# Reordering the tokens' stage on GpSimd and VectorE in an alignment and feed-forward kernel

### What does this kernel compute?

```python
def _pairwise_euclidean(a, b):
    aa = jnp.sum(a * a, axis=-1)[:, None]
    bb = jnp.sum(b * b, axis=-1)[None, :]
    ab = a @ b.T
    return jnp.sqrt(jnp.maximum(aa + bb - 2.0 * ab, 0.0))
...
def _align_one(small, large):
    D = _pairwise_euclidean(small, large)
    R = _dtw_cost(D)
    i_idx, j_idx, valid = _backtrack(R, T_small, T_large)
    contrib = small[i_idx] * valid[:, None].astype(small.dtype)
    expanded = jnp.zeros((T_large, d), dtype=small.dtype).at[j_idx].add(contrib)
...
x = x + _L0_xattn_ref(ctx_1024, _layernorm(x, axis=-1))
x = x + _L0_ffn_ref(_layernorm(x, axis=-1), w1, b1, w2, b2)
```

### What was edited?

E is cleared in slots 0 to 6 and 32 to 39 only. Two memsets go behind the lengths. On GpSimd the lengths of load k stand ahead of the spread parts of load k+2. On VectorE the reciprocals of load 1 stand straight behind the statistics of load 3, `distances` is cut into its product and its addition, and the first masks go from the middle of the statistics to behind the addition of load 1. The counts that others wait for are moved by one.

```diff
@@ -451,16 +451,15 @@
             nc.gpsimd.memset(bcarry[:, :], 0.0).then_inc(slot_const, 1)
             nc.gpsimd.memset(order_back[:, W:W + 1], -1.0).then_inc(slot_const, 1)
 
-            nc.gpsimd.memset(E[:, :, :], 0.0).then_inc(pool_const, 1)
+            nc.gpsimd.memset(E[:, 0:CH - 1, :], 0.0).then_inc(pool_const, 1)
+            nc.gpsimd.memset(E[:, HR:SLOTS, :], 0.0).then_inc(pool_const, 1)
             nc.gpsimd.memset(ident_bf[:, :], 0.0).then_inc(pool_const, 1)
             for i, shift in enumerate(SHIFTS):
                 nc.gpsimd.memset(shifts[:, i:i + 1], shift).then_inc(shifts_made, 1)
-            pool.wait_ge(pool_const, 2)
+            pool.wait_ge(pool_const, 3)
             nc.gpsimd.memset(bass.AP(E, HR * EW, [[SLOTS * EW, P], [CH, 4], [TW + 1, NC]]), BIG).then_inc(pool_const, 1)
             nc.gpsimd.affine_select(out=ident_bf[:, :], in_=ident_bf[:, :], compare_op=ALU.not_equal, fill=1.0,
                                     base=0, pattern=[[-1, P]], channel_multiplier=1).then_inc(pool_const, 1)
-            nc.gpsimd.memset(b2_rows[:, :], 0.0).then_inc(pool_const, 1)
-            nc.gpsimd.memset(ones[:, :], 1.0).then_inc(pool_const, 1)
 
             def spread_of(k):
                 us = slice(UL * k, UL * k + UL)
@@ -504,13 +503,15 @@
 
             pool.wait_ge(ctx_split, 1)
             nc.gpsimd.tensor_tensor(S_r1[:, :, :], S[:, :, :], S_hi[:, :, :], ALU.subtract).then_inc(ctx_rest, 1)
-            for k in range(LOADS - 1):
-                spread_of(k)
-            token_lengths(0)
-            spread_of(LOADS - 1)
-            token_lengths(1)
-            token_lengths(2)
+            spread_of(0)
+            spread_of(1)
+            for k in range(LOADS - 2):
+                token_lengths(k)
+                spread_of(k + 2)
+            token_lengths(LOADS - 2)
             token_lengths(LOADS - 1)
+            nc.gpsimd.memset(b2_rows[:, :], 0.0).then_inc(pool_const, 1)
+            nc.gpsimd.memset(ones[:, :], 1.0).then_inc(pool_const, 1)
 
             pool.wait_ge(prefilled, 16 * QUADS)
             for g in range(NG - 1):
@@ -529,7 +530,7 @@
                 act.wait_ge(prods_made, made)
                 if hs is None:
                     nc.scalar.activation(norms[:, k, :, :, :], norms[:, k, :, :, :], ACT.Relu).then_inc(clamped, 1)
-                act.wait_ge(pool_const, 3)
+                act.wait_ge(pool_const, 4)
                 for e in range(2):
                     if hs is None:
                         act.wait_ge(clamped, k + 1)
@@ -630,7 +631,7 @@
             nc.scalar.activation(b1_q[:, :], b1_q[:, :], ACT.Relu, bias=shifts[:, 1:2], scale=-1.0).then_inc(b_shift, 1)
             nc.scalar.activation(b2_q[:, :], b2_q[:, :], ACT.Relu, bias=shifts[:, 1:2], scale=-1.0).then_inc(b_shift, 1)
             act.wait_ge(b_shift, 4)
-            act.wait_ge(pool_const, 5)
+            act.wait_ge(pool_const, 6)
             nc.scalar.activation(b1_s[:, :], b1_q[:, :], ACT.Identity, bias=shifts[:, 3:4],
                                  scale=-ACT_ONE / W_ONE).then_inc(b_clip, 1)
             nc.scalar.activation(b2_rows[0:1, :], b2_q[0:1, :], ACT.Identity, bias=shifts[0:1, 4:5],
@@ -827,10 +828,12 @@
                 nc.vector.transpose(turned_back[:, k % 2, :, :, :].rearrange("p e u i -> p (e u i)"),
                                     dist_banks[k][:, :, :].rearrange("p a b -> p (a b)")).then_inc(prods_made, 1)
 
-            def distances(k):
+            def scaled(k):
                 v.wait_ge(prods_made, 3 * k + 1)
                 nc.vector.tensor_tensor(flat(norms[:, k, :, :, :]), flat(turned_back[:, k % 2, :, :, :]), scale_by(k),
                                         ALU.mult).then_inc(prods_made, 1)
+
+            def lengthened(k):
                 v.wait_ge(prods_made, 3 * k + 2)
                 v.wait_ge(lengths_made, 2 * k + 2)
                 nc.vector.tensor_tensor(flat(norms[:, k, :, :, :]), flat(norms[:, k, :, :, :]), flat(lengths[:, k % 2, :, :, :]),
@@ -923,23 +926,23 @@
                     moments(k, j)
 
             load_moments(0)
-            for j in range(B // 2):
-                moments(1, j)
-            first_masks()
-            for j in range(B // 2, UL):
-                moments(1, j)
+            load_moments(1)
             load_moments(2)
             scales(0)
             load_moments(3)
+            scales(1)
             turned(0)
-            scales(1)
-            distances(0)
+            scaled(0)
+            lengthened(0)
             turned(1)
             scales(2)
-            distances(1)
+            scaled(1)
+            lengthened(1)
+            first_masks()
             turned(2)
+            scaled(2)
             scales(3)
-            distances(2)
+            lengthened(2)
             last_distances(0)
             last_distances(1)
             order_masks()
@@ -1287,7 +1290,7 @@
             dots(3)
 
 
-            pe.wait_ge(pool_const, 4)
+            pe.wait_ge(pool_const, 5)
             pe.wait_ge(w_clip, 2)
             for n in range(NH):
                 if n >= 2:
@@ -1383,7 +1386,7 @@
                 if n0:
                     mm.then_inc(y_done, 1)
 
-            pe.wait_ge(pool_const, 6)
+            pe.wait_ge(pool_const, 7)
             pe.wait_ge(b_clip, 2)
             pe.wait_ge(wT_copied, NH)
             pe.wait_ge(prods_made, 3 * (LOADS - 1) + 8)
```

### What did one profiled run look like?

How to read it: one execution, slowest core, us unless ns; L and a number is a source line. 1 busy time by engine, 2 the same in 40 slices (tenths; PEclk the granted TensorE clock), 3 DMA queues, 4 the chain that set the end, 5 groups by cost and what they waited for, 6 DMA issues and landing times.

```text
span 177.0 us, 3519 instructions
## 1 busy us (share of the span) xinstructions
PE 115.9 (65%) x1123; PEld 79.8 (45%) x1123; DVE 152.1 (86%) x732; ACT 107.8 (61%) x203; POOL 40.5 (23%) x101
## 2 busy tenths in 40 slices
PE   6999970000028698000007979999999999999991
PEld 6798960000015473000002435655666666666680
DVE  4899968999999999999999479998898999896361
ACT  3687676699998010053150089878777777878720
POOL 7964896000000000000000000014050413222250
PEclk9999996555555556755555799999999999999999
DMA  5997008400009950020203422005454637282948
GB/s 147 355 349 224 6 0 335 171 0 0 2 4 312 344 175 0 0 74 2 74 3 131 65 41 33 0 0 63 59 62 58 72 52 83 40 98 25 114 50 191
DMA packets 19554, 16.88 MB, mean 95 GB/s; under 512 B 5712, under 2 KB 19152, under 8 KB 19408
## 3 DMA queue, kind: packets, MB, share of 16 engines
q1 hardware_dynamic: 14288, 12.69, 22.5%
q0 software_dynamic: 3808, 3.67, 17.1%
q10 hardware_dynamic: 1440, 0.30, 0.8%
HBM read 7.48 MB, written 9.18 MB: 94 GB/s over the span
## 4 chain that ended last, share of the span: by engine, by line
DVE 40%; PE 38%; POOL 7%; DMA 6%; ACT 3%; issue 2%; SPq 2%; POOLq 0%; DVEq 0%; ACTq 0%
PE y L1381 14%; PE h L1362 9%; DMA X<-in_x_dram 6%; DVE R L913 6%; DVE Y L1139 5%; PE t L1362 5%; PE h L1403 3%; DVE A L885 3%; DVE carry L903 3%; DVE M L904 3%; DVE enter L1122 3%; PE e L1321 3%; POOL lengths L499 3%; DVE bcarry L1121 3%; SPq L356 2%
## 5 line engine op out<-in xcount | busy, mean ns | idle before, releaser
L520 POOL DMA_DIRECT2D out_dram<-E x14 | 17.0, 1217 | 125.7 <-DVE E L1108 125.7
L1381 PE MATMUL y<-w2T,XT 128*128 128x256 bf16 x240 | 35.8, 273 | 0.0
L1381 PEld LDWEIGHTS y<-w2T,XT 128*128 128x128 bf16 x240 | 23.3, 98 | 14.0 <-DVE XT L1052 0.3
L694 ACT ACTIVATE h_int<-h,b_s 128x512 int16<-128x512 f32 x37 | 25.3, 686 | 4.9 <-PE h L1362 4.3
L1403 PE MATMUL h<-w1T 128*128 128x512 bf16 x21 | 8.0, 546 | 23.8 <-DVE enter L1122 23.8
L1362 PE MATMUL h<-M,w1T 128*128 128x512 bf16 x74 | 21.9, 380 | 0.8 <-ACT M L687 0.7
L1301 PE MATMUL t<-ident_bf,w_raw 128*128 128x128 bf16 x32 | 4.6, 311 | 26.9 <-ACT w_raw L628 25.2
L1098 DVE TENSOR_SCALAR XT<-h_int 128x1024 bf16<-128x1024 int16 x28 | 12.1, 440 | 8.2 <-ACT h_int L694 8.2
L1301 PEld LDWEIGHTS t<-ident_bf,w_raw 128*128 128x128 bf16 x32 | 3.1, 147 | 28.4 <-issue 25.5
L1403 PEld LDWEIGHTS h<-w1T 128*128 128x128 bf16 x21 | 2.5, 130 | 28.5 <-DVE enter L1122 24.6
L694 ACT ACTIVATE h_int<-t,b_s 128x512 int16<-128x512 f32 x19 | 13.0, 686 | 3.4 <-PE t L1362 3.2
(11 more groups left out here) (239 smaller groups left out, 304.8 us busy)
## 6 DMA issues: line engine op xcount, KB each, us to landing
X<-in_x_dram SPq DMA_DIRECT2D x8, 512.0 KB, 9.0
out_dram<-E POOLq DMA_DIRECT2D x14, 256.0 KB, 4.3
w_raw<-in_L_ffn_w_dram SPq DMA_DIRECT2D x2, 1024.0 KB, 5.9
out_dram<-b_s SPq DMA_DIRECT2D x2, 1024.0 KB, 5.9
out_dram<-b_s SPq DMA_DIRECT2D x2, 768.0 KB, 9.5
S<-in_ctx_dram SPq DMA_DIRECT2D x1, 512.0 KB, 4.0
out_dram<-E SPq DMA_DIRECT2D x4, 128.0 KB, 3.2
path_dram<-A SPq DMA_DIRECT2D x3, 160.0 KB, 1.8
```

What stands on the lines that cost most here:

```text
L520: nc.gpsimd.dma_start(tiles_out[:, b:b + 2, quad_of(g, 2 * h), :], res[:, g % 2, 2 * h:2 * h + 2, :], accum_op=ALU.add).then_inc(out_store ...
L694: nc.scalar.activation(h_int[:, g % 2, n, :], hidden_banks[i % 3][:, :], ACT.Identity, bias=b1_s[:, n:n + 1], scale=1.0 / W_ONE).then_inc( ...
L1381: mm = nc.tensor.matmul(results(g, t, t + 1)[:, 0, :], hq[:, g % 2, n, t * P:t * P + P], w2T[:, n, :], start=(n == 0 and not bias), stop=( ...
```

### How long did it take before?

| what | us |
|---|---|
| time before, median of 3 (range) | 178.85 (178.79 to 178.98) |
| the profiled execution's own time | 178.78 |
| span of the profile | 177.0 |
| VectorE busy in the whole span | 152.1 |
| first mask operations on VectorE | 10.90 to 12.45 |
| GpSimd's last lengths end | 29.57 |
| VectorE's last reciprocal starts | 25.97 |
| VectorE idle, waiting for lengths, load 1; load 3 | 1.45; 0.58 |
| time warp starts (transposes out of E) | 32.83 |

### Did it help?

Run time went up by 0.51%.

The changed kernel took 179.84 us (median of 5 runs, 179.66 to 180.14), the kernel before 178.91 us (5 runs, 178.79 to 179.15). The ratio is 1.0051, 95% interval 1.0038 to 1.0065: slower by 0.93 us. The profiled execution took 179.84 us with a span of 178.0 us, against 177.0 us.

The account below looks back on a forecast made before the run. The prediction took the stage to end on VectorE's last additions, which wait for GpSimd's lengths of load 3. Adding +0.3 us for reciprocal order and +0.4 for blocking gave 179.5 us, between 178.6 and 180.5.

Parts of the forecast that it names:

- GpSimd's work after 16.7 us only changes its order and gives nothing: GpSimd after 16.8 us: the same operations in another order, so the sum of its work gains nothing.
- The last reciprocal comes at 27.3 to 27.8 us: VectorE, carrying the masks with most idle time gone: last reciprocal at about 27.3 to 27.8 us, against 25.97 before.
- the term of +0.3 us for the late reciprocal: Lengths of load 3 on GpSimd, after the last reciprocal: end at 29.6 to 30.2 us against 29.57; +0.3 us.
- the 0.58 us of idle time ahead of VectorE's addition on the last lengths: VectorE's wait for GpSimd's lengths of load 3 before the addition at 29.67 us; counted among idle time mostly gone.
- The shorter clearing lets GpSimd's subtraction block VectorE's first additions: Kernel start: the 2.13 us subtraction moves from 8.22 to about 6.5 us, possibly blocking VectorE's two-input additions from 6.62 us.
- The term of 0.4 us for what is not hidden: Kernel start: if blocked, context and statistics start up to 2 us later; slack hides most, perhaps 0.4 us remains.
- More meetings of the two engines in the stretch after 16.7 us: GpSimd and VectorE block each other, as when a 0.69 us product took 1.10 us; more such meetings likely.
- The way to the other side: Nothing blocks and lengths end 0.8 us sooner as VectorE's idle time is filled: 178.2 us; faster overall had chance 0.17.

### Why the prediction came out right, and where its steps were off

The forecast was 179.5 us (178.6 to 180.5), slower being likeliest; 179.84 us was measured, against 178.91 us.

The sum came within 0.25 us of the outcome (+0.7 us forecast, +0.93 us measured) with one term too small and one too large. The way was right, the closeness of the number partly luck.

**Main cause.** The change takes 1.5 us of mask operations out of a stretch in which VectorE would otherwise wait for the tokens' transfer, and puts them into the stretch after 16.7 us, where GpSimd and VectorE hand work back and forth. With the masks and the clearing put back and the rest of the change kept, the kernel was at 1.0012 of before (0.9995 to 1.0029); with the clearing alone put back, masks still late, it stayed at 1.0030 (1.0013 to 1.0048); and on the kernel before, moving the masks alone cost 1.75 us. The traces show it more sharply than the times. From VectorE's first reciprocal to the start of the time warp the changed kernel needs 16.91 us, and 16.89 us when the start isn't blocked; with the masks alone put back it needs 16.32 us, with masks and clearing put back 16.32 us, and the kernel before 16.23 us. So of the 0.74 us by which the time warp starts later, the late masks make 0.6 us; the new order makes 0.1 us and a later first reciprocal (16.66 against 16.60 us) the rest. The last reciprocal itself comes 1.51 us later (27.48 against 25.97 us), but GpSimd was busy with the lengths of load 2 until 27.01 us anyway, so only 0.79 us of it turn into idle time there.

**GpSimd's work after 16.7 us only changes its order and gives nothing.** Right for the order alone. With the masks and clearing back, GpSimd worked without a pause for 12.7 us up to the last lengths, 12.8 us before. But the order matters once the masks are late: it then saves about 1 us, as VectorE no longer waits 1.45 us for the lengths of load 1.

**The last reciprocal comes at 27.3 to 27.8 us.** Right: 27.48 us. The prediction ended the last lengths between 29.6 and 30.2 us; they ended at 30.31 us. From the start of the reciprocal to their end 2.83 us passed where 2.3 were reckoned: 0.32 us until GpSimd's first product started, and 2.51 us (27.80 to 30.31) for the two small products and the sums, as that product waited for VectorE's addition and took 0.72 instead of 0.22 us. So the term of +0.3 us for the late reciprocal was too small; it measured about 0.6 us. The prediction also took the 0.58 us of idle time ahead of VectorE's addition on the last lengths as mostly gone; it grew to 1.15 us.

**The shorter clearing lets GpSimd's subtraction block VectorE's first additions.** Right, and seen in full: 2.12 us for a 4-column addition, and 0.16 us again when the subtraction was made to wait. The term of 0.4 us for what is not hidden was too large as far as the traces go. The statistics of load 2 need the tokens that land near 15.3 us, and they ended at 16.7 us in both kernels. The two variants of the changed kernel without the block (all of E cleared; the subtraction made to wait) had their first reciprocal 0.2 and 0.1 us sooner. It is hidden because the masks are gone from there. On the kernel before, with the masks in their place, the same start cost 1.87 us. How much of the 0.93 us it makes in the changed kernel isn't settled: the ratios without it, 1.0026 and 1.0030, lie 0.2 to 0.45 us under the two of the changed kernel, 1.0042 and 1.0051, with intervals that overlap, while the traces give it 0.1 to 0.2 us.

**More meetings of the two engines in the stretch after 16.7 us.** Right in kind. Ahead of the last reciprocal an addition took 0.99 instead of 0.69 us and a product 0.82 instead of 0.69 us, together 0.43 us; in the kernel before, the longest such case (1.10 us) lay behind it. The 0.99 us also stands in the kernel with masks and clearing put back, so it goes with the new order and not with the masks.

The Trainium skill, "SBUF — State Buffer", section "Who interferes with whom", says that the two engines share a pair of SBUF ports under an exclusive lock, and that a VectorE instruction with two SBUF inputs contends with a GpSimd instruction that reads SBUF, but not with one that only writes it. The trace agrees on both: in the kernel before, the same addition ran in 0.17 us at 6.62 us, in the middle of the clearing of E (4.80 to 7.07 us), and in the changed one it took 2.12 us beside the subtraction.

**The way to the other side (nothing blocks, idle time filled, 178.2 us)** did not come about. Idle time was filled, but ahead of the last reciprocal only, and 1.15 us came back behind it as a wait for the last lengths.

### What carries over to other kernels?

Where an engine waits for a transfer, small work beside it is free, and such slack is spent once: here a late start (1.87 us alone) and moved masks (1.75 us alone) cost 0.93 us together with a new order, and one of them put back by itself can tell a wrong tale (with the masks alone put back the kernel took 1.7 us more than before, though their new place is the main cost). Before shortening an operation that is off the critical path, look at what the freed engine does next and which short operation of its neighbour that will meet. Where two engines hand a chain back and forth, price a move by when the last hand-over happens, not by the idle time that it fills.

### What did the runs show of the hardware?

- A small operation waited out the whole of a long one: a VectorE addition of 4 columns took 2.12 us beside a 2.12 us GpSimd subtraction. In another profile of the same kernel it started 0.20 us behind the subtraction (6.69 against 6.49 us), took 1.94 us, and ended with it as well. The blocked time stands in the profile as the length of the blocked instruction, not as idle time.
- It also struck VectorE operations with one tensor input: where the masks ran beside GpSimd's lengths, three of them with one tensor of 32 to 192 columns took 0.53 to 0.60 us instead of 0.20 to 0.25. Statistics and 32x32 transposes kept their time beside GpSimd (8 statistics in 2.71 us and a transpose in 0.70 us, with lengths at the same time).
- Eight equal transposes on TensorE, started at the same point, 13.01 us, took 1.13 to 1.91 us in five profiles of four kernels, and 1.04 us once they stood at 14 us or later in the changed kernel, with the profile's granted clock at 1.00 (the level of 2.4 GHz) from 11 to 15 us in all five. All had TensorE idle near 8.5 us, by 0.62 to 0.80 us, and the longer idle time did not go with the longer transposes. What sets the length wasn't isolated.
